# Graph network on one core: who issues the row copies in the setup, and how two column lists are compacted

**Profiler page.** How to read it: one execution, slowest core, us unless ns; L and a number is a source line. 1 busy time by engine, 2 the same in 40 slices (tenths; PEclk the granted TensorE clock), 3 DMA queues, 4 the chain that set the end, 5 groups by cost and what they waited for, 6 DMA issues and landing times. The chain is left out here.

```text
span 6445.1 us, 117511 instructions
## 1 busy us (share of the span) xinstructions
PE 4584.9 (71%) x28601; PEld 3572.9 (55%) x28601; DVE 5311.0 (82%) x27199; ACT 4692.3 (73%) x14259; POOL 3868.7 (60%) x3880
## 2 busy tenths in 40 slices
PE   0404333332699996999969999949996769888882
PEld 0203222221588885888857767636654557666661
DVE  2785777776699996999959999957776859999996
ACT  0703888887599995999959999955554648888884
POOL 3007777773677755666646666537763446777775
PEclk9955555555799998999979999979998989999995
DMA  9109555553688874666636666646656954444441
GB/s 210 18 17 74 138 130 129 128 131 104 165 244 245 244 223 129 212 210 211 202 123 196 202 203 204 193 138 201 202 189 235 300 182 149 158 145 145 155 149 45
DMA packets 608006, 1075.90 MB, mean 167 GB/s; under 512 B 263699, under 2 KB 370014, under 8 KB 607192
## 3 DMA queue, kind: packets, MB, share of 16 engines
q1 hardware_dynamic: 425368, 761.94, 37.7%
q0 software_dynamic: 129920, 280.46, 17.6%
q10 hardware_dynamic: 52032, 25.99, 2.4%
HBM read 564.38 MB, written 530.59 MB: 170 GB/s over the span
## 5 line engine op out<-in xcount | busy, mean ns | idle before, releaser
L1922 POOL DMA_INDIRECT xs<-tab,rec x1176 | 1160.3, 987 | 489.5 <-issue 282.2
L2049 ACT ACTIVATE st<-xs,cb 128x128 f32<-128x128 f32 x2352 | 814.5, 401 | 0.7 <-DVE cg L1640 0.7
L1980 PE MATMUL p_y<-w_all,xt 128*128 128x258 f32 x2352 | 725.5, 391 | 33.7 <-DVE cA L2138 33.1
L2173 DVE SCALAR_TENSOR_TENSOR st<-st,cg 128x128 f32<-128x128 f32 x2352 | 714.6, 344 | 37.3 <-ACT st L2049 32.5
L1450 POOL DMA_INDIRECT in<-in_x,rec x392 | 390.3, 996 | 532.6 <-DMA rec<-meta 417.9
L2057 ACT ACTIVATE z<-p_a 128x384 f32<-128x384 f32 x1176 | 573.9, 488 | 109.8 <-PE p_a L1817 98.0
L2138 DVE CUSTOM_DVE_ANT_0 junk<-p_y,xs 128x129 f32<-128x129 f32 x2352 | 580.0, 283 | 22.7 <-PE p_y L1980 20.0
L1077 PE MATMUL p_m<-b_rows,ones_bf 3*128 3x512 bf16 x224 | 100.3, 448 | 657.7 <-ACT z L1120 657.5
L2755 POOL DMA_INDIRECT xs<-res,rec x392 | 427.0, 1089 | 191.4 <-issue 97.0
L2040 ACT ACTIVATE xt<-p_t 128x256 f32<-128x256 f32 (+1 forms) x1221 | 448.8, 368 | 126.6 <-PE p_t L1964 122.4
L891 ACT ACTIVATE o<-y,norm 128x127 f32<-128x127 f32 (+1 forms) x1176 | 513.8, 488 | 6.6 <-DVE norm L885 6.6
(11 more groups left out here) (772 smaller groups left out, 16330.4 us busy)
## 6 DMA issues: line engine op xcount, KB each, us to landing
states<-st SPq DMA_DIRECT2D x168, 910.0 KB
own<-tab SPq DMA_DIRECT2D x168, 448.0 KB
tab<-o SPq DMA_DIRECT2D x168, 448.0 KB
runs<-run SPq DMA_DIRECT2D x112, 448.0 KB, 2.9
tab<-out SPq DMA_DIRECT2D x112, 448.0 KB
x<-tab SPq DMA_DIRECT2D x112, 448.0 KB
xd<-tab SPq DMA_DIRECT2D x168, 192.0 KB, 4.3
angles<-st SPq DMA_DIRECT2D x56, 532.0 KB, 2.9
```

The source lines that it names most:

```text
L1922: pool.indirect_dma_start(xs[:, i, j, 0:D], None, table, bass.IndirectOffsetOnAxis(ap=rec[:, i, SRC, j : j + 1], axis=0)).then_inc(got_in[ ...
L1980: ins = pe.matmul(p_y[two(c, i)][:, 0 : H * X1], xt[:, four(c, i), 0:D], k.w_qk[:], start=True, stop=True)
L2049: ins = act.activation(state_of(r, j)[:, h, :], xs[:, c.slot(UB), j, 0:D], ACT.Copy, scale=co.b[:, c.slot(2), h, j : j + 1])
L2173: ins = dve.scalar_tensor_tensor(mine[:, h, :], prev[:, h, :], co.g[:, c.slot(2), h, j : j + 1], mine[:, h, :], ALU.mult, ALU.add)
```

**Starting point.**

| what | value |
|---|---|
| time, median of 3 runs | 6450.31 us (6431.56 to 6450.78) |
| the profiled execution | 6446.87 us, span 6445.1 us |
| VectorE / ScalarE busy over the span | 82% / 73% |
| TensorE / GpSimd busy over the span | 71% / 60% |
| the setup's records are stored (start of that issue) | 475.91 us |
| VectorE, ScalarE and TensorE busy in the 80 us from 80 to 160 us | 0.00 us each |
| DMA in the same 80 us | 205 GB/s |
| granted TensorE clock, 0 to 240 us / 330 to 420 us | 1.00 / 0.52 |

**Reference program.**

```python
edge_index = jnp.stack([src, dst])
x = _layernorm(x + _L0_gnn_ref(x, edge_index, W, b, ln_gamma, ln_beta))              # GCN
x = _layernorm(x + _L1_gnn_ref(x, edge_index, edge_weight1, ...))                    # 3 attention layers
x = _layernorm(x + _L2_gnn_ref(x, edge_index, ...))                                  # mean of neighbours
x = _layernorm(x + _L3_gnn_ref(x, edge_index, edge_attr_128, ...))                   # gated attention

def _L0_gnn_ref(x, edge_index, W, b, ln_gamma, ln_beta):
    h = x @ W
    src = jnp.concatenate([edge_index[0], loops])
    dst = jnp.concatenate([edge_index[1], loops])
    deg = segment_sum(ones, dst)
    dinv = jnp.where(deg > 0, rsqrt(deg), 0.0)
    out = segment_sum(h[src] * (dinv[src] * dinv[dst])[:, None], dst) + b
    ...
```

**Change tried.** SyncE issues the 32 row copies in place of ScalarE. It keeps at most two in flight, through two semaphores that take turns, and places them behind its own loads; a store of gathered rows follows every third copy. In `together` a column's number and the distance that it still has to move are packed in one integer (column number times 2^9, plus the distance), so a step moves one list: one operation takes the bit, one clears the columns that leave, one predicated copy moves them. The column number is unpacked at the end.

```diff
--- before.py
+++ after.py
@@ -268,7 +268,7 @@
         self.hot = sb(f"{name}_hot", [P, 2, P])
         self.hot_t = sb(f"{name}_hot_t", [P, 2, P])
 
-    def together(self, dve, step, picked, value, w):
+    def together(self, dve, step, picked, first, w):
 
         k = self.k
         COLS = k.COLS
@@ -277,20 +277,18 @@
         step(dve.tensor_tensor_scan(w.f2[:], w.f1[:], w.f0[:], 0.0, ALU.mult, ALU.add))
         step(dve.tensor_scalar(self.count[:], w.f2[:, COLS - 1 : COLS], -1.0, float(COLS), ALU.mult, ALU.add))
         step(dve.tensor_tensor(w.f2[:], w.f2[:], picked, ALU.mult))
-        far, nxt = w.i0, w.i1
+        item, nxt = w.i0, w.i1
         v, o = w.e0, w.e1
-        step(dve.tensor_copy(far[:], w.f2[:]))
-        step(dve.tensor_copy(v[:], value))
+        step(dve.scalar_tensor_tensor(item[:], w.iota[:, 0:COLS], float(1 << k.BITS), w.f2[:], ALU.mult, ALU.add))
         for b in range(k.BITS):
             s, n = 1 << b, COLS - (1 << b)
             m = self.moves[:, b, :]
-            step(dve.tensor_scalar(m, far[:], b, 1, ALU.logical_shift_right, ALU.bitwise_and))
-            step(dve.tensor_copy(o[:], v[:]))
-            step(dve.copy_predicated(o[:, 0:n], m[:, s:COLS], v[:, s:COLS]))
-            step(dve.tensor_tensor(w.i2[:], far[:], m, ALU.mult))
-            step(dve.tensor_tensor(nxt[:], far[:], w.i2[:], ALU.subtract))
-            step(dve.copy_predicated(nxt[:, 0:n], m[:, s:COLS], far[:, s:COLS]))
-            far, nxt, v, o = nxt, far, o, v
+            step(dve.tensor_scalar(m, item[:], b, 1, ALU.logical_shift_right, ALU.bitwise_and))
+            step(dve.scalar_tensor_tensor(nxt[:], m, 0, item[:], ALU.is_equal, ALU.mult))
+            step(dve.copy_predicated(nxt[:, 0:n], m[:, s:COLS], item[:, s:COLS]))
+            item, nxt = nxt, item
+        step(dve.tensor_scalar(nxt[:], item[:], k.BITS, None, ALU.logical_shift_right))
+        step(dve.tensor_scalar(v[:], nxt[:], first, None, ALU.add))
         step(dve.scalar_tensor_tensor(o[:], w.iota[:, 0:COLS], self.count[:], v[:], ALU.is_lt, ALU.mult))
         return o, v
 
@@ -414,21 +412,18 @@
                 sp.dma_start(w_in[:], A["weight"].rearrange("(p c) o -> p (c o)", p=P)).then_inc(loaded, 16)
                 src = A["src"].rearrange("(p b j) -> p b j", p=P, j=J)
 
-                def one(t, u):
-                    if isinstance(t, int) and t == 0 and u == UB - 1:
-                        with nc.allow_non_contiguous_dma(reason="columns of gains"):
-                            for tile, ap in k.raw.loads:
-                                sp.dma_start(tile, ap).then_inc(raw_in, 16)
-                    ch = Chunk(early, t, u, EAHEAD)
-                    if ch.there:
-                        wait(sp, got_in[ch.slot(UB)], ch.use(UB) * 16 * J)
-                        sp.dma_start(idx[:, ch.slot(UB), :], src[:, ch.n, :]).then_inc(idx_in[ch.slot(UB)], 16)
-                    ch = Chunk(early, t, u)
-                    if ch.there:
-                        wait(sp, got_in[ch.slot(UB)], (ch.use(UB) + 1) * 16 * J)
-                        sp.dma_start(rows(k.xsrc)[:, ch.n, :], got[:, ch.slot(UB)].rearrange("p j d -> p (j d)")).then_inc(put_out[ch.slot(UB)], 16)
-
-                walk(early, sp, one, EAHEAD, 0)
+                for u in range(early.NB):
+                    sp.dma_start(idx[:, u, :], src[:, u, :]).then_inc(idx_in[u], 16)
+                with nc.allow_non_contiguous_dma(reason="columns of gains"):
+                    for tile, ap in k.raw.loads:
+                        sp.dma_start(tile, ap).then_inc(raw_in, 16)
+                for q in range(PIECES):
+                    wait(sp, k.x_copied[q % 2], q // 2 * 16)
+                    sp.dma_start(pieces(k.x_info, PIECES)[q, :, 0:D], pieces(A["x"], PIECES)[q]).then_inc(k.x_copied[q % 2], 16)
+                    if q % 3 == 2 and q // 3 < early.NB:
+                        u = q // 3
+                        sp.wait_ge(got_in[u], 16 * J)
+                        sp.dma_start(rows(k.xsrc)[:, u, :], got[:, u].rearrange("p j d -> p (j d)")).then_inc(put_out[u], 16)
                 sp.wait_ge(raw_in, 16 * len(k.raw.loads))
                 sp.wait_ge(made, 1)
                 sp.dma_start(k.meta.rearrange("p b f j -> p (b f j)"),
@@ -437,8 +432,8 @@
                 sp.dma_start(k.share.rearrange("(p c) f -> p (c f)", p=P), share[:]).then_inc(stored, 16)
                 sp.dma_start(k.inner.rearrange("p b j -> p (b j)"), inner[:]).then_inc(stored, 16)
                 sp.wait_ge(stored, 64)
-                for u in range(UB):
-                    sp.wait_ge(put_out[u], early.TN * 16)
+                for u in range(early.NB):
+                    sp.wait_ge(put_out[u], 16)
 
             @b.gpsimd
             def _(pool):
@@ -478,8 +473,6 @@
 
             @b.scalar
             def _(act):
-                for q in range(PIECES):
-                    act.dma_start(pieces(k.x_info, PIECES)[q, :, 0:D], pieces(A["x"], PIECES)[q]).then_inc(k.x_copied, 16)
                 act.wait_ge(end_turned, 1)
                 for i in range(END_BLOCKS):
                     n = min(END_COLS, COLS - i * END_COLS)
@@ -633,10 +626,9 @@
 
                 step(dve.tensor_scalar(lo[:], end[:], -1.0, 1.0, ALU.mult, ALU.add))
                 step(dve.tensor_copy(inner[:], lo[:]))
-                e_list, e_spare = ends.together(dve, step, lo[:], slot[:], w)
+                e_list, e_spare = ends.together(dve, step, lo[:], slot[:, 0:1], w)
                 step(dve.tensor_copy(a0[:], e_list[:]))
-                step(dve.tensor_copy(tmp[:], slot[:]))
-                n_list, n_spare = alone.together(dve, step, none[:], tmp[:], w)
+                n_list, n_spare = alone.together(dve, step, none[:], slot[:, 0:1], w)
                 step(dve.tensor_copy(a1[:], n_list[:]))
                 dve.nop().then_inc(ask, 1)
                 dve.wait_ge(told, BASES)
@@ -1442,7 +1434,8 @@
             i = c.slot(UB)
             wait(pool, n.rec_in[i], (c.use(UB) + 1) * 16, n.passed)
             if not plain(c) and c.n == k.early.NB:
-                pool.wait_ge(k.x_copied, PIECES * 16)
+                for half in k.x_copied:
+                    pool.wait_ge(half, PIECES // 2 * 16)
                 pool.wait_ge(k.x_placed, PLACES * 16)
             for j in range(J):
                 mine = bass.IndirectOffsetOnAxis(ap=n.rec[:, i, NODE, j : j + 1], axis=0)
@@ -3131,7 +3124,7 @@
     k.N = n_nodes
     dram = lambda n, s, d=F32: nc.dram_tensor(n, s, d, kind="Internal").ap()
     k.xsrc = dram("xsrc", [k.NR, D])
-    k.x_copied, k.x_placed = nc.alloc_semaphore("x_copied"), nc.alloc_semaphore("x_placed")
+    k.x_copied, k.x_placed = [nc.alloc_semaphore(f"x_copied{i}") for i in range(2)], nc.alloc_semaphore("x_placed")
     k.x_info = dram("x_info", [k.NR, D + 2])
     k.tab = [dram("tab0", [k.NR, D]), dram("tab1", [k.NR, D])]
     k.res = dram("res", [k.NR, D])
@@ -3170,7 +3163,7 @@
             k.raw = Raw(k, raw)
             setup(k)
             k.end_phase()
-            k.sems += [k.x_copied, k.x_placed]
+            k.sems += [*k.x_copied, k.x_placed]
             gcn(k)
             k.end_phase()
         src, dst = k.tab[1], k.tab[0]
```

**After the run.** Change in run time: -2.5%.

The changed kernel takes 6283.47 us (median of 8 runs, 6271.36 to 6288.3), the kernel before 6442.24 us beside it (8 runs). The ratio is 0.975, 95% interval 0.9738 to 0.9762, so 159 us are gone. The profiled execution has a span of 6275.3 us.

A forecast was written before the change was run, and what follows sets the result against it. The copy queue on ScalarE was taken to set the histogram's start, with compactions and records following in one chain. Gains of 124 + 6 + 25 = 155 us gave 6295 us, range 6270 to 6325.

The forecast's parts named there:

- Placed: VectorE's signal in the setup that ScalarE's Sign rows await; predicted near 54 us, from idle at 61.0 and 28 rows taking 6.8.
- The Sign rows' earlier start: ScalarE's Sign rows in the setup's histogram were to move from 178.5 to 54 us, a gain of 124 us.
- The loads: Setup loads, landed at 13.13 us before, would no longer start beside the row copies; estimated gain 6 us.
- The compactions: On VectorE's chain behind the histogram, nine steps fall from 28.2 to about 15 us; two lists save about 25 us.
- The two feared losses: In the histogram, TensorE at the low clock level and copies still running beside it could take back some gain; no size given.
- The strongest way to a slower time: Two copies in flight last past 500 us, delaying SyncE's record stores beyond 476; about 6490 us; chance of slower 0.02.

**Why the prediction was right.**

The forecast was a fall of 155 us to 6295, in a range of 6270 to 6325; the fall was 159 us, to 6283.47. Of the 12 us between 6295 and 6283, 8 come from the kernel before, whose median went from 6450.31 us (3 runs) to 6442.24 (8 runs), and 4 from the fall.

**The main cause: ScalarE was held in the issue of 32 row copies, 167.72 us from the start, and its half of the histogram stood behind them in its program.** That forecast held. With the copies moved to SyncE and nothing else changed the kernel took 6320.44 us, 132.4 less than the 6452.81 us of the kernel before on the same chip, and the Sign rows began at 47.32 instead of 178.48 us. That it is the place in the program and not the engine was shown by giving the copies back to ScalarE behind the histogram: its Sign rows still began at 47.11, its issues again took over 156 us, and the kernel stayed 150 us faster.

Term by term:

- "Placed", the signal that ScalarE's Sign rows wait for, was put near 54 us in the kernel before, read back from VectorE's idle time and its 28 finished one-hot rows. The first of these rows indeed began at 53.94 us there:

```profile
53.94 7.08 DVE L616 TENSOR_SCALAR lo<-iota_h,lo 128x392 bf16<-128x392 f16 x28
```

- The Sign rows' earlier start, 131.19 us, holds two terms of the forecast together: the start near 54 us in place of 178.5 (124) and the loads' (6).
- The loads: VectorE's first instruction moved from 13.13 to 6.63 us, 6.5 for an estimated 6. The 32 copies no longer start ahead of them. The forecast gives no working for its 6, so that it came so near is partly luck.
- The compactions were forecast to save 25 us and saved 27.3 in the profile (13.44 for the first, 13.85 for the second with a copy ahead of it); alone, they made the kernel 26.9 us faster. The small miss has three parts: the fused operation was priced at 0.63 us from one with a float operand list and took 0.57 on the packed integers, eighteen times; the predicated copies, priced at up to 0.60, shrink to 0.31 as the distance grows; and the copy ahead of the second list, 0.4 with its gap, falls away.
- The two feared losses did not come. The granted clock was 1.00 throughout the histogram, its higher level, and the Sign rows took 114.57 us beside copies at a DMA share of 1.06 and 114.56 without any.
- The strongest way to a slower time, copies that last past 500 us with two in flight, did not come either: the last was issued at 188.3 us. Without SyncE's waits, which hold the copies to two, the ratio to the kernel before was 0.9737 for 0.975, the same within the intervals.

The Trainium skill, "DMA: Bandwidth & Descriptors", section "Issuing engines are not separate DMA queues", says that DMAs run on the same 16 engines whichever engine starts them, and that starting them on several engines saves only the sequencer's time for it, which it calls usually small beside the DMA. The first half agrees with the trace: 32 copies take about 164 us from the first issue to the last in either queue (0.8 to 164.1, 24.0 to 188.3). The second does not describe this kernel: in the kernel before an issue had a median of 5.05 us, about the time that passed from copy to copy, and that time on ScalarE was the prize.

What the sum left out is 1.4 us, and no part of the change earned it: VectorE's wait for one group of TensorE products was 1.73 us for 3.13, then 1.74 with the copies behind the histogram, but again 3.13 with only SyncE's waits removed. That is luck. With 131.18 (up to the end of the histogram) and 27.28 for the lists (from the profile with the lists alone changed) that makes 159.86, and the records are stored 159.84 us earlier.

**What to carry to other kernels.**

A DMA issue is an instruction of its engine, and it can hold that engine. In the kernel before the first two issues took 1.55 us together; the median of the 32 was 5.05 us, near the 5.3 us that passed from copy to copy (163.3 us for 31). Look in the timeline for a long issue row ahead of an engine's first arithmetic, then for who idles for that engine; bulk copies belong on an engine with nothing urgent behind them, or behind the urgent work. And in a dependent chain of small VectorE operations look at the operation count: packing two lists into one number left three operations of six in a step and halved the nine steps of a compaction (28.2 to 14.1 us).

**What was not expected of the hardware.**

With nothing holding the copies back, an issue cost about the same on either engine's queue (5.05 us median on ScalarE, 4.68 on SyncE, for copies of 784 KB), against 0.49 us with at most two in flight. About two copies went in freely: in the kernel before the first two issues took 1.55 us together and the third lasted until 7.24 us, and with the copies behind the histogram the first two took 1.56. Whether it is the queue's length in copies or in descriptors that blocks was not tried.

One GpSimd gather, normally about 1 us to issue, took far longer in the changed kernel. The timeline of GpSimd:

```profile
56.17 1.05 POOL L469 DMA_INDIRECT got<-in_x,idx  x1 [0.30 <-issue]
57.53 11.74 POOL L469 DMA_INDIRECT got<-in_x,idx  x1 [0.30 <-issue]
69.57 0.95 POOL L469 DMA_INDIRECT got<-in_x,idx  x1 [0.30 <-issue]
```

It costs nothing here, since the records that close the setup are not stored before 316 us. It falls beside VectorE's unbroken run of 91 one-hot operations (47.35 to 69.15). The Trainium skill, "SBUF — State Buffer", section "SBUF: two separate sides", has a warning, 'The "DVE blocks DMA" trap', that GpSimd cannot write descriptors while VectorE runs an operation in a 2-port perf mode. No run here shows which mode these operations run in, and the runs do not bear it out as the only cause: with the copies moved behind the histogram VectorE ran 32.03 us without a break over the same gathers (126 operations from 47.17 us), and none took over 1.30 us. With copies in flight there were stalls of 16.13 us (copies alone changed), 9.88 us (SyncE's waits removed) and 4.32 us (lists alone changed, beside a VectorE run of 6.78 us), but none over 1.30 in the kernel before, beside a run of 7.08 us. What the copies do to it stays open.

The granted clock can also come back for a moment in a stretch in which TensorE does little. In the changed kernel two pairs of products that otherwise take 1.51 to 1.68 us a pair took 0.93 and 0.82; the windows around them, in the kernel before and in the changed one, have a granted clock of 0.50 and 0.89, its lower level of 1.2 GHz and mostly its higher one. TensorE had just done two longer pairs in both. In the kernel before the clock rose as well, but behind the products: the last of them ended at 400.58 us, and the clock was 0.84 from 401 to 402 us and 1.00 from 402 to 404. What set the moment of the rise stays open.

```profile
397.00:401.00 4.00, 2.98 (x4) 1.17 (x4) 0.87 (x2) 0.00 (x0) 0.00 (x0) 0.50 0.00 0
```

```profile
238.00:242.00 4.00, 2.00 (x5) 0.68 (x4) 1.78 (x3) 0.00 (x0) 0.00 (x0) 0.89 0.00 0
```
